# Expert feed-forward with one token tile: w1's products 128 columns wide, w2's products three blocks later in the same stream

### What does this kernel compute?

```python
x_flat = x.reshape(N, D)
probs = jax.nn.softmax(x_flat @ router_w.T, axis=-1)
chosen_e = jnp.argmax(probs, axis=-1)
chosen_p = jnp.max(probs, axis=-1)
...
buf = jnp.zeros((E, C, D)).at[chosen_e, pos_c].add(x_flat * kept[:, None])
h = jax.nn.gelu(jnp.einsum('ecd,edf->ecf', buf, w1) + b1[:, None, :], approximate=False)
eo = jnp.einsum('ecf,efd->ecd', h, w2) + b2[:, None, :]
y = eo[chosen_e, pos_c] * (chosen_p * kept)[:, None]
```

### Which lines change?

An expert now takes one of three paths through two nested branches: three tiles, two tiles, or one. The paths for three and two tiles hold the same products as before, in the same order. In the path for one tile w1's products are 128 columns wide, and w2's products for a block follow three blocks later in the same stream (`LAG`). ScalarE and VectorE are as before, 256 columns wide for such an expert.

```diff
+LAG = 3
...
-            def result(e, s, j):
+            def result_part(e, s, j, f):
                 ps = result_bank(e, j)
                 tile_ = slice(j * P, (j + 1) * P)
-                mm(ps[:, 0:D], b2_row[:, e:e + 1].to_broadcast([B2R, P]), b2_parts[:, :], start=True, stop=False)
+                if f == 0:
+                    mm(ps[:, 0:D], b2_row[:, e:e + 1].to_broadcast([B2R, P]), b2_parts[:, :], start=True, stop=False)
+                if j == 0 and f == FC // 2 and e + 1 < E:
+                    turn(e + 1, 1 - s)
+                if j == 0 or e + 1 == E:
+                    pe.wait_ge(hlo_made, e * FC + (f + 1))
...
+                for n, (h_, w_) in enumerate(((h_hi, w2_hi), (h_hi, w2_lo), (h_lo, w2_hi))):
+                    ins = mm(ps[:, 0:D], h_[:, f, tile_], w_[s][:, f, :], start=False, stop=(f == FC - 1 and n == 2))
+                if f == FC - 1:
+                    ins.then_inc(y_full[j], 1)
+
+            def result(e, s, j):
                 for f in range(FC):
...
+                    result_part(e, s, j, f)
 
             def hidden_all(e, s, width):
                 for f in range(FC):
...
+                    hidden_step(e, s, f, width)
+
+            def hidden_step(e, s, f, width):
+                if e == 0 and f == (0 if width == CAP else 2):
+                    turn_part(0, 0, 1)
+                if e * FC + f >= 4:
+                    pe.wait_ge(h_made, e * FC + f - 3)
+                hidden(e, s, f, width)
 
             def expert(e):
 
                 s = e % 2
                 tiles = (tiles_code >> (e * 2)) & 3
-                with pe.If(tiles > JT - 2):
+                with pe.If(tiles > 1):
                     hidden_all(e, s, CAP)
+                    results(e, s, 3)
                 with pe.Else():
-                    hidden_all(e, s, CAP - P)
+                    with pe.If(tiles > 0):
+                        hidden_all(e, s, 2 * P)
+                        results(e, s, 2)
+                    with pe.Else():
+                        single(e, s)
...
+            def single(e, s):
+
                 if e + 1 == E:
...
+                    for j in range(1, JT):
+                        pe.sem_inc(y_full[j], 1)
+                for f in range(FC + LAG):
+                    if f < FC:
+                        hidden_step(e, s, f, P)
+                    if f == LAG:
+                        bank_free(e, 0)
+                    if f >= LAG:
+                        result_part(e, s, 0, f - LAG)
+                if e + 1 < E:
+                    for j in range(1, JT):
                         pe.sem_inc(y_full[j], 1)
```

More of the change, by code:

```diff
@@ L1243, in hidden @@
                 ins.then_inc(h_full, 1)
-            def result(e, s, j):
+            def result_part(e, s, j, f):
                 ps = result_bank(e, j)
                 tile_ = slice(j * P, (j + 1) * P)
-                mm(ps[:, 0:D], b2_row[:, e:e + 1].to_broadcast([B2R, P]), b2_parts[:, :], start=True, stop=False)
-                for f in range(FC):
[L1250 to L1260, removed]
+                if f == 0:
[4 more added lines that the diff above has]
+                    pe.wait_ge(hlo_made, e * FC + (f + 1))
+                    if e + 1 < E or f < FC // 2:
+                        pe.wait_ge(w2lo_made, e * 4 + f // 2 + 1)
+                    else:
+                        pe.wait_ge(w2lo_last, f // 2 - 1)
+                for n, (h_, w_) in enumerate(((h_hi, w2_hi), (h_hi, w2_lo), (h_lo, w2_hi))):
+                    ins = mm(ps[:, 0:D], h_[:, f, tile_], w_[s][:, f, :], start=False, stop=(f == FC - 1 and n == 2))
+                if f == FC - 1:
+                    ins.then_inc(y_full[j], 1)
@@ L1262, in hidden_all @@
+            def result(e, s, j):
+                for f in range(FC):
+                    result_part(e, s, j, f)
             def hidden_all(e, s, width):
                 for f in range(FC):
[L1264 to L1268, removed]
+                    hidden_step(e, s, f, width)
@@ L1273, in expert @@
                 tiles = (tiles_code >> (e * 2)) & 3
-                with pe.If(tiles > JT - 2):
+                with pe.If(tiles > 1):
                     hidden_all(e, s, CAP)
+                    results(e, s, 3)
                 with pe.Else():
-                    hidden_all(e, s, CAP - P)
-                if e + 1 == E:
[L1279 to L1296, removed]
+                    with pe.If(tiles > 0):
+                        hidden_all(e, s, 2 * P)
+                        results(e, s, 2)
@@ new lines, in expert, with bank_free, results @@
+                    with pe.Else():
+                        single(e, s)
+            def bank_free(e, j):
+                if e and j == 0:
+                    pe.wait_ge(y_made, JT * e - 1)
+                if j and JT * e + j >= 2 and e + 1 < E:
+                    pe.wait_ge(y_made, JT * e + j - 1)
+            def results(e, s, count):
+                for j in tile_order(e):
+                    if j < count:
+                        if e + 1 == E and j:
+                            pe.wait_ge(gTlo_made, len(TURNS) * E)
+                        bank_free(e, j)
+                        result(e, s, j)
+                    else:
+                        pe.sem_inc(y_full[j], 1)
@@ new lines, in single @@
+            def single(e, s):
+                if e + 1 == E:
+                    for j in range(1, JT):
+                        pe.sem_inc(y_full[j], 1)
+                for f in range(FC + LAG):
[7 more added lines that the diff above has]
+                    for j in range(1, JT):
```

### What did one profiled run look like?

How to read it: one execution, slowest core, us unless ns; L and a number is a source line. 1 busy time by engine, 2 the same in 40 slices (tenths; PEclk the granted TensorE clock), 3 DMA queues, 4 the chain that set the end, 5 groups by cost and what they waited for, 6 DMA issues and landing times.

```text
span 314.8 us, 5552 instructions
## 1 busy us (share of the span) xinstructions
PE 281.8 (90%) x1846; PEld 198.4 (63%) x1846; DVE 210.4 (67%) x507; ACT 180.9 (57%) x336; POOL 151.4 (48%) x217
## 2 busy tenths in 40 slices
PE   1889799989999999999999912999999999999991
PEld 0636346454463536534443702999999999999991
DVE  2788185557897838877679762678674866373780
ACT  6443944745426634254836433589793979393970
POOL 6689994774014100000010047348989686838182
PEclk9999999999999999999999965799999999999999
DMA  7965179001380056000303666465566666630000
GB/s 244 267 154 128 24 166 300 4 2 46 80 186 0 1 172 168 0 3 17 123 2 134 234 174 213 101 237 176 178 191 222 193 213 162 221 93 19 25 23 13
DMA packets 31764, 38.63 MB, mean 123 GB/s; under 512 B 7107, under 2 KB 25047, under 8 KB 31729
## 3 DMA queue, kind: packets, MB, share of 16 engines
q1 hardware_dynamic: 29425, 33.05, 35.5%
q0 software_dynamic: 2304, 5.14, 5.7%
HBM read 24.93 MB, written 8.03 MB: 105 GB/s over the span
## 4 chain that ended last, share of the span: by engine, by line
PE 77%; DVE 8%; ACT 7%; DMA 3%; issue 2%; POOL 2%; POOLq 0%; ACTq 0%; DVEq 0%
PE bank L1241 15%; PE bank L1259 14%; PE bank L1006 6%; PE bank L1030 5%; PE bank L969 4%; PE bank L1009 4%; PE bank L970 4%; PE bank L1033 4%; PE bank L1107 4%; PE bank L903 3%; PE bank L1013 2%; PE bank L1220 2%; PE bank L893 2%; DMA xg<-rows,tok_load 1%; PE bank L975 1%
## 5 line engine op out<-in xcount | busy, mean ns | idle before, releaser
L1385 ACT ACTIVATE pt<-bank 128x512 f32<-128x512 f32 x80 | 46.5, 597 | 45.3 <-PE bank L1009 35.4
L1625 DVE TENSOR_REDUCE mx<-bank 128x4 f32<-128x512 f32 x64 | 41.8, 683 | 11.7 <-PE bank L970 11.2
L1532 ACT ACTIVATE h<-bank,b1T 128x256 f32<-128x256 f32 (+1 forms) x64 | 34.5, 539 | 23.2 <-PE bank L1241 21.5
L846 POOL TENSOR_TENSOR w_lo<-w_sb,w_hi 128x512 fp32r<-128x512 f32 x26 | 32.8, 1291 | 23.7 <-ACT w_hi L1539 23.7
L1259 PE MATMUL bank<-w_hi,h_hi 128*128 128x256 f32 x136 | 40.5, 298 | 0.2 <-DVE h_lo L1900 0.2
L1259 PE MATMUL bank<-w_hi,h_lo 128*128 128x256 f32 x136 | 38.3, 282 | 0.0
L1259 PE MATMUL bank<-w_lo,h_hi 128*128 128x256 f32 x136 | 38.3, 281 | 0.0
L786 POOL TENSOR_SCALAR var<-xr 128x1 f32<-128x1 f32 (+1 forms) x7 | 1.6, 226 | 73.6 <-DVE xr L1682 57.9
L1009 PE MATMUL bank<-qs,ks_main 128*128 128x512 f32 x64 | 36.2, 580 | 0.0
L970 PE MATMUL bank<-kd_hi,q_hi 128*128 128x512 f32 x64 | 35.0, 583 | 0.0
L1533 ACT ACTIVATE h_hi<-bank,b1T 128x256 fp32r<-128x256 f32 (+1 forms) x64 | 34.6, 540 | 0.0
(11 more groups left out here) (214 smaller groups left out, 620.3 us busy)
## 6 DMA issues: line engine op xcount, KB each, us to landing
w_sb<-in_L_ffn_w_dram SPq DMA_DIRECT2D x16, 1024.0 KB, 5.6
qs<-q_hi SPq DMA_DIRECT2D x32, 128.0 KB, 2.4
xr<-in_x_dram SPq DMA_DIRECT2D x4, 512.0 KB, 5.1
qs<-q_lo SPq DMA_DIRECT2D x16, 128.0 KB, 2.4
out_dram<-xr SPq DMA_DIRECT2D x4, 512.0 KB, 4.0
rows<-xr SPq DMA_DIRECT2D x3, 520.0 KB, 3.4
ks_main<-k_dram SPq DMA_DIRECT2D x12, 64.0 KB, 2.2
wkv_sb<-in_L_xattn_Wkv_dram SPq DMA_DIRECT2D x1, 512.0 KB, 5.1
```

The source lines that it names most:

```text
L846: p.tensor_tensor(w2_lo[e % 2][:, fs, :], w2_sb[e % 2][:, fs, :], w2_hi[e % 2][:, fs, :].bitcast(F32), ALU.subtract).then_inc(w2lo_made, 1)
L1385: a.activation(pt[:, n % UN, :], st_bank[n % 2][:, :], ACT.Exp, scale=SCALE).then_inc(exp_done, 1)
L1532: a.activation(h32[:, f % HB, 0:width], h_bank[f % 4][:, 0:width], ACT.Gelu, bias=b_)
L1625: v.tensor_reduce(mx[:, t, 4 * u:4 * u + 4], scan_bank(c, n)[:, :].rearrange("p (h m) -> p h m", h=4), AX_X, ALU.max).then_inc(scan_read, 1)
```

### How long did it take before?

| | |
|---|---|
| median of 3 runs | 316.75 us (316.72 to 316.76) |
| profiled execution, its own time | 316.55 us |
| its span in the trace | 314.8 us |
| TensorE busy | 281.8 us, 90% of the span |
| ScalarE, VectorE, GpSimd busy | 57%, 67%, 48% |
| TensorE's share of the chain that ended last | 77% |
| w2's products (line 1259), each of three terms | 136 matmuls of 256 columns: 17 token tiles |
| w1's products (line 1241), each of three terms | 48 of 384 columns, 80 of 256 columns |

### What happened to the run time?

Change in run time: +13.1%.

| | before | after |
|---|---|---|
| median | 316.75 us | 358.78 us (356.89 to 360.29) |
| ratio | | 1.131 (95% interval 1.128 to 1.134) |
| profiled execution, its own time | 316.55 us | 357.93 us |
| its span | 314.8 us | 356.2 us |
| granted TensorE clock, mean | 0.970 | 0.901 |

The change makes the kernel 13% slower. First, the page of the kernel after: TensorE's busy time, the clock by slices of 8.9 us, and the instruction queue.

What follows compares the result with a forecast made beforehand. TensorE was taken to bound the expert stage; 0.1 us (seventh expert) plus 0.5 us (eighth) gave 0.6 us, half-length products about 1.8 us; 0.85 us between them gave 315.9 us, range 314.8 to 327.5 us.

Steps and rivals of the forecast that it cites:

- fewer branches stand in the path: TensorE's path at the other widths: products kept, fewer branches, which idle times show as nearly free; no size given.
- the sum: Last two experts: 0.1 us sooner from the seventh's chain and 0.5 us in the eighth, 0.6 us saved.
- the lag of three blocks: Eighth expert: w2's products three blocks behind w1's hide ScalarE's gelus, so 0.5 us is saved there.
- The pace of a narrow product at the full clock: One-tile experts' w1 products: 0.11 us apart like the transposes, instead of 0.12; 48 products save 0.5 us per expert.
- The other bound of the prediction: One-tile experts: a product really half as long, 0.06 us; ScalarE's 5.7 us paces the eighth, about 1.8 us saved.
- The worth of the narrow products alone: 128-wide w1 products in the last two experts: 0.6 us saved, 0.5 us of it in the eighth.
- the seventh expert would give almost nothing: Seventh expert: of 0.5 us saved on its products little reaches the end; its chain starts only 0.1 us sooner.
- ScalarE's chain: Seventh expert: 16 gelus in 5.7 us, w2's rounding, next expert's tokens release TensorE's next w1 product; only 0.1 us sooner.
- The feared price of plain f32: One-tile experts' w1 products: 0.23 us instead of 0.12, 96 products add 10.7 us, 327.4 us; chance of slower 0.40.

### Why was the prediction wrong?

**The main cause of the 42 us is the layout of the code.** The prediction said in half a sentence that fewer branches stand in the path and that idle times show them as nearly free. They were free as they stood: with TensorE's paths fixed at build time and nothing else changed, the old kernel took 1.0007 (0.9992 to 1.0022) of its time. But its jumps passed at most 48 products each (50 in the first expert). The change makes one branch of a whole expert, with blocks of 129, 104 and 79 products, and each path jumps over the others. With these branches alone, and every product as before, the kernel took 347.94 us: 31 of the 42 us. TensorE stood still before five of the eight experts for 22.0 us in sum (23.1 us in the changed kernel), and the clock, which the old kernel had at 1.00 from 201 us on, was at half behind four of these gaps; behind the shortest (1.57 us in the changed kernel) it stayed at 1.00. Of the other 11 us, by one execution each, the lag on top of the branches took 2.8 us (350.69 us with 256-wide products, mostly longer gaps) and the narrow width 8.1 us. Two never-taken blocks of 129 products put before each expert of the old kernel took it to 369.78 us. Without branches the changed kernel's products took 318.86 us. The number of conditions does not explain it: the old kernel evaluates three per expert, the changed one at most two.

**What TensorE waits for in a gap** is probably the code; the trace does not show it outright. Packets on instruction queue 8 rise from 15 without branches to 20 in the old kernel, 29 in the changed one and 36 with the never-taken blocks. In the longest gap of the changed kernel (306.83 to 314.60 us), the last stretch of DMA traffic reads (one character or number per slice of 0.14 us, from 309 us):

```profile
GB/s 0 0 0 0 29 177 133 29 0 0 0 0 0 0 0 0 0 0 0 0 0 0 117 0 0 0 0 0 0 0 0 0 0 0 0 0 0 0 0 0
...
q8 instruction: 1, 0.02, 1.0%
```

The bytes up to 310.1 us are stores of the tokens; the one transfer after them, near 312 us, is the packet of code, and the first product comes at 314.60. What fills the 2.5 us between the two is not shown. Two other gaps line up no better: before the eighth expert the packet came near 330.7 us, ahead of the gap, and in the gap of 1.57 us queue 8 moved none. The Trainium skill, in "Runtime: NRT & Kernel Launch", section "Instruction fetch mechanics", says that code is fetched in 16 KiB blocks in sequence, and that "A taken branch whose target isn't in the current 2-page window forces a DMA fetch of the target page before execution can continue". The trace agrees on the size: 29 packets move 0.48 MB, 16.6 KB each. That a jump has to wait for its block fits the packets and the gaps, but no run isolates it. The gap is not the same for each jump: a jump over 79 products alone showed none, two jumps over 183 and 129 showed 6.79 us. That products already issued hide the first part is likely, and was not tested by itself; nor was the distance varied by itself.

**The clock was missing from the sum.** The prediction priced a narrow product at the full clock. In the changed kernel the last two experts begin behind gaps of 7.77 and 2.96 us, at a granted clock of 0.50. A 128-wide product there starts 0.21 us after the one before it, as long as a 256-wide one takes at that clock, and the clock stayed at 0.50 from the first product at 314.60 through 327 us, with TensorE busy all the time. It rose near 329.6 us, when w2's 256-wide products ran by themselves. With 256 columns in the same order, behind much the same gaps (24.4 us in sum), it rose some 4.5 us after the first product and the kernel took 350.69 us: the narrow width costs 8.1 us there. With the paths fixed at build time, where TensorE's longest wait at the last two experts was 1.21 us, the narrow products ran at a clock of 1.00 throughout. So the narrow stream did not lower the clock here; it failed to raise it.

**The lag does not hide the gelus; it delays them.** The prediction counted on the lag of three blocks to hide the gelus of the last expert. Without branches, narrow products in the lag's order took 318.86 us, and narrow products without the lag 316.65 us. The profiles of these two place 1.6 of the 2.2 us in the last two experts, and 0.4 us ahead of the expert stage, where they do not differ. ScalarE gets a block of hidden values only every 1.03 us once w2's products stand between them (three products of w2 and six of w1), where it needs 0.72 us for two gelus. In the seventh expert the last gelu is issued 7.4 us after the first product instead of 6.3 us; w2's rounding and the next expert's tokens come behind it, and the eighth expert's first product waits 1.21 us for them. In the eighth, the last block's gelus and its subtraction stand open at the end; three blocks of w2's products run behind the last w1 product, and TensorE then waits another 0.28 us for the subtraction.

**What held.** The pace of a narrow product at the full clock, 0.11 us, read from the transposes, was measured: a pair starts 0.22 us after the pair before it. The other bound of the prediction, a product half as long as a 256-wide one, was not seen. The Trainium skill, in "TensorE: Matmul & The Clock Gate", section "LDWEIGHTS (loading the stationary operand)", gives P / 1.2 ns for the load of P columns, by which 128 columns are estimated at 107 ns. The pace at the full clock is close to that; at half the clock the trace has 0.21 us for load and product, and there the measurement decides. The worth of the narrow products alone, forecast as 0.6 us, came out at 0.5 us (with no branches and no lag, ratio 0.9985, 0.997 to 1.0, to the old kernel), too near the noise to be sure of. That the seventh expert would give almost nothing held too: with narrow products and no lag the eighth started 9.19 us after it instead of 9.32 us. The prediction read ScalarE's chain as what releases the eighth expert's first product; in the old kernel that product came at TensorE's own pace, 0.11 us after w2's last one, and only with narrow products did it come late, 0.38 us after. The feared price of plain f32, four times the time of a product, did not appear. The prediction had named "slower" as a likely side only for that price, so that the time ended there is luck. The forecast of 315.9 us thus missed in the step on branches, left the clock out, and had the sign of the lag wrong; what was left was a gain of half a microsecond.

### What carries over to other kernels?

The run-time branches here cost by the code that a path jumps over, not by their comparisons: keep the alternatives short (jumps over up to 48 products were free here; in the changed kernel jumps over two or three blocks of 79 to 129 left gaps of 1.6 to 7.8 us), or put what all paths share outside. A gap on TensorE can be paid twice, in idle time and in the clock behind it, as with four of the five gaps here, and narrow products kept the clock down long after. Before spreading products to hide a consumer, look whether that consumer already keeps pace: here it did, and the spreading delayed it.

### What was not expected of the hardware?

At the granted clock of 0.50 a dense stream of 128-wide f32 products with w2's 256-wide ones between them did not get the full clock back in more than 12 us (314.60 to 327 us in the changed kernel), while the same stream with 256-wide ones throughout had it after about 4.5 us; started at 1.00, the narrow stream kept it (291 to 297 us in the kernel without branches). And at the full clock a 128-wide product of this kind with an operand of its own took 0.111 us from start to start, hardly less than the 0.119 us of a 256-wide one.
